# Message passing on one core: 26 dense batches instead of 23, and a GpSimd memset ahead of every gather

## Chip, core and metric

The kernel runs on one core of one Trainium2 chip. The metric is device time in microseconds (us), the median of several executions, and lower is better. One more execution was recorded by the hardware profiler; all durations of single instructions below come from it.

## What is computed

A graph layer on 6250 nodes of 128 features, with 206250 directed edges sorted by destination, three edge types and three node types:

```
h = max(layernorm(x), 0)
src = h[edge_src]
parts = [relu(h)]
for t in range(3):
    msg = relu(src @ W_e[t].T + b_e[t])
    msg = where(edge_type == t, msg, 0)
    parts.append(segment_sum(msg, edge_dst, num_segments=N))
agg = concatenate(parts, axis=1)
updated[n] = agg[n] @ W_n[node_type[n]].T + b_n[node_type[n]]
out = x + updated + h
```

## The kernel before

**Opening.** A table of all messages is made once: for each node and each type the row relu(h W + b), 49 blocks of 128 nodes, written to HBM as `message_table`. TensorE transposes and multiplies, ScalarE normalises, SyncE stores. At the same time VectorE turns the edge lists into keys. `weT` holds the edge weights for this part and is read last by the table's matmuls (L701, L707).

**Two ways to sum the messages.** Edges are sorted by destination, so a run of edges touches a narrow window of destinations. The first E0 edges go by *gathered groups*, the rest by *dense windows*.

*Gathered groups.* A group is 512 edges, four tiles of 128. For each tile GpSimd issues one indirect DMA (L647) that fetches 128 rows of the table into `rows`, which has 6 slots (`SLOTS`). TensorE multiplies each tile with a one-hot matrix made by VectorE (`hot`, L1205) in `gathered` (L763 to L773): four f32 matmuls, eight instructions in the trace. VectorE adds the result to `acc` (L1297 in `add`). Group s may be fetched only when group s-6 has been multiplied: GpSimd waits for `grp_mm` ahead of a group's first gather (L645). The groups are taken from the last to the first (`group_at`).

*Dense windows.* A window is 15 tiles of 128 edges, 1920 edges. No row is fetched for it. VectorE makes one-hot matrices of source block and destination (L1216, L1225, L1230), TensorE multiplies them into counts (`count`, L791), ScalarE copies the counts out of PSUM as f16 (L957), and TensorE multiplies the counts with the whole table, held in SBUF in three bf16 planes of one type (`product`, L807). A batch is two windows and is worked once for each of the three types, so there are NQ = 3 x BATCHES passes. A pass has 6 calls of `count` (46 matmuls), 7 calls of `product` of 7 matmuls of 384 columns each (49), one sum of the three planes (L1318), one transpose (L814) and two adds (L1297). `D_OFF` and `D_WID` say which of the 64 destination columns each of the 15 tiles may touch, and `CUT` divides the 64 columns into 7 pieces of at most 512 PSUM elements, 49 for each column. The widths sum to 112 before, so one window's counts stream 112 x 49 = 5488 columns.

**Order.** With 23 batches there are 46 windows, E0 = 117930, 231 groups (924 gathers) and 69 passes. One step s of the main loop (L835 on TensorE, L1370 on VectorE, L992 on ScalarE) holds one gathered group, at most one finished block, and its share of dense pieces. `dealt` spreads 891 dense pieces evenly over steps 1 to NS-7, weighted by size, and `plan` puts each block's `finish` (L817, the node weights, L829) in the step after its last sum. The six last groups have no dense piece beside them. GpSimd's queue holds nothing but gathers in the loop.

Of the kernel before, what the change touches and what calls it, by code (L numbers as in the profile page):

```python
# [15 lines left out]
TPG = 4  # L16
# [8 lines left out]
PAD_SRC = 2666666  # L25
PAD_TYPE = -T * PAD_SRC

BATCHES = 23
BW = 2
WT = 15  # L30
WE = WT * P
LEAD = 2
SLOTS = 6
OFF = (0, 3, 9, 11)
WID = (8, 8, 7, 9)
WS = 9
MID = 9
WG = 20
D_OFF = (0, 4, 9, 13, 17, 21, 25, 29, 33, 37, 40, 44, 48, 51, 55)
D_WID = (9, 9, 7, 7, 7, 7, 6, 6, 6, 7, 8, 7, 8, 9, 9)  # L40
D_WS = 9
D_MID = 27
D_AT = (0, 7, 12)
ROUND = 12582912.0
SL = 64
CUT = (0, 10, 20, 29, 39, 48, 56, 64)
UNITS = ((0, 1), (2, 3), (4, 5, 6))
OWN = ((0, 1, 2, 3), (5, 6, 7, 8), (10, 11, 12, 13, 14))
CROSS = (4, 9)
# [8 lines left out]
SLOPE = 15.5  # L58
SLACK = 64
AHEAD = 72  # L60


def build(nc, x, src, dst, etype, ntype, w_e, b_e, w_n, b_n, out):
# [9 lines left out]
    TD = T * D  # L73
    NW = BATCHES * BW
    E0 = E - NW * WE
    LR = LEAD + NW
    GD = -(-E0 // GE)
    NS = GD
    SF = E0 // GE
    SR = E0 - SF * GE  # L80
    PIECES = len(CUT) - 1
    NQ = T * BATCHES
    NA = LEFT + NB * P + SL
# [10 lines left out]
    assert HB * max(z - a for a, z in zip(CUT, CUT[1:])) <= 512 and CUT[-1] == SL  # L94
    assert 5 * EW <= T * NA and EW % 4 == 0 and OFF[-1] + WS == WG and D_OFF[-1] + D_WS == SL and T * JT < 2048
    assert LEFT >= D_MID and SLOPE * G * 1.0 <= N and P < GD <= 2 * P
# [51 lines left out]
    def plan(hand):  # L148
        at = {i: s for s in range(D0, D1 + 1) for kind, i in hand[s] if kind == "prod"}
        last = [at[q * MC + MC - 1] for q in range(NQ)]  # L150
        wide_done = [last[NQ - BATCHES + w // BW] + 2 for w in range(NW)]
        ready = [max([s for s in range(NS) if touches(group_at(s), i)] + [wide_done[w] for w in range(NW) if wide_touches(w, i)])
# [46 lines left out]
        return [j for j in range(NB) if FIN[j] == s]  # L199


    SPLIT = (-1, -1, -1, 0, 0, 0, 2)

    def splits_at(s):
        return [m for m in range(MC) if SPLIT[m] == s]
# [2 lines left out]
    def kept_step(k):  # L208
        t, c = divmod(k, MC)
        a, z = (PROD_STEP[t * BATCHES * MC] if t else SPLIT[-1]) + 5, PROD_STEP[((t + 1) * BATCHES - 2) * MC]  # L210
        return a + (z - 6 - a) * c // (MC - 1)

    KEEP = [kept_step(k) for k in range((T - 1) * MC)]
    FETCH = [PROD_STEP[((k // MC + 1) * BATCHES - 1) * MC + k % MC] for k in range((T - 1) * MC)]

# [6 lines left out]
    with ExitStack() as ctx:  # L222
# [3 lines left out]
        def sem(name):  # L226
            return ctx.enter_context(nc.semaphore(name))
# [55 lines left out]
        col_s = sb("col_s", [1, -(-GD // 4) * 4], I32)  # L283
        col_d = sb("col_d", [1, BATCHES, 4], I32)
        flag = sb("flag", [1, 4], I32)
# [15 lines left out]
        weT = sb("weT", [P, TD])  # L301
# [82 lines left out]
        tab_mm = sem("tab_mm")  # L384
        tab_msg = [sem(f"tab_msg{i}") for i in range(UN)]
        tab_out = [sem(f"tab_out{i}") for i in range(MN)]
        landed = [sem(f"landed{i}") for i in range(SLOTS)]
        hot_ok = sem("hot_ok")
        grp_mm = sem("grp_mm")
# [71 lines left out]
        def wide_keys(to, m):  # L461
            n = 2 * TPG
            b = (m - PAIR) // 2
            return (to[:, :, b * n:(b + 1) * n].rearrange("p w (c h) -> p c h w", h=2),
                    psE[m % 2][:, :].rearrange("p (c h w) -> p c h w", h=2, w=HALF)[:, :, :, LEAD:LR])

# [10 lines left out]
        def _(sp):  # L477
# [20 lines left out]
            def dense_tiles(e0):  # L498
                return e0[E0 - LEAD * WE:E].rearrange("(w u j) -> w u j", u=WT, j=P)

# [103 lines left out]
        @block.gpsimd  # L604
        def _(pool):
            pool.iota(iota_p, [[1, P]], base=0, channel_multiplier=0,
                      allow_small_or_imprecise_dtypes=True).then_inc(consts, 1)
            pool.iota(iota_c[:, :], [[0, 1]], base=0, channel_multiplier=1,
                      allow_small_or_imprecise_dtypes=True).then_inc(consts, 1)
            pool.memset(xb[:, NF * D:NB * D], 0.0).then_inc(xpad, 1)  # L610
            pool.memset(e_src[:, GE:EW], PAD_SRC).then_inc(pads, 1)
            pool.memset(e_typ[:, GE:EW], PAD_TYPE).then_inc(pads, 1)
            pool.memset(e_aux, FAR)
            pool.memset(e_dst[:, GE:EW], FAR).then_inc(pads, 1)
            pool.iota(bound[:, 0:SB_], [[4 * P, SB_]], base=0, channel_multiplier=4,
                      allow_small_or_imprecise_dtypes=True).then_inc(consts, 1)
            pool.iota(bound[:, SB_:GB], [[0, 1]], base=E0 // P - LEAD * WT, channel_multiplier=WT,
                      allow_small_or_imprecise_dtypes=True).then_inc(consts, 1)

            pool.iota(iota_j[:, :], [[1, HB * D_WS]], base=1, channel_multiplier=0,  # L620
                      allow_small_or_imprecise_dtypes=True).then_inc(consts, 1)
            pool.iota(iota_l[:, :], [[1, P]], base=1, channel_multiplier=0,
                      allow_small_or_imprecise_dtypes=True).then_inc(consts, 1)

            pool.wait_ge(consts, 6)
            pool.wait_ge(edges_in, 16 * EDGE_LOADS)
            for h in range(2):
                pool.memset(far(e_typ)[h * HALF:h * HALF + LEAD, :], PAD_TYPE).then_inc(lead_ok, 1)
                pool.wait_ge(lead_ok, h + 1)
            for k in range(ZEROES):  # L630
                pool.wait_ge(h_ok, CHUNKS[0] + k + 1)
                a = 5 * EW + k * GE
                pool.memset(flat[:, a:min(a + GE, T * NA)], 0.0).then_inc(acc_zero, 1)
            for done, array in enumerate((1, 0, 3, 2, 4)):
                pool.wait_ge(edge_done, done + 1)
                for k in range(4):
                    a = array * EW + k * EW // 4
                    pool.memset(flat[:, a:a + EW // 4], 0.0).then_inc(acc_zero, 1)

            pool.wait_ge(turn_a, IDX + SB_)  # L640
            for s in range(MN):
                pool.wait_ge(tab_out[s], ROWS_OUT[s])
            for s in range(NS):
                if s >= SLOTS:
                    pool.wait_ge(grp_mm, s - (SLOTS - 1))  # L645
                for u in range(TPG):
                    pool.indirect_dma_start(  # L647
                        out=rows[:, s % SLOTS, u, :], out_offset=None, in_=table_rows,
                        in_offset=bass.IndirectOffsetOnAxis(ap=idx[:, group_at(s), u:u + 1], axis=0),
                    ).then_inc(landed[s % SLOTS], 16)  # L650


            pool.wait_ge(ctl_ok, 1)
            rest = pool.value_load(flag[0:1, 0:1], min_val=0, max_val=1)
            with pool.If(rest > 0):
                pool.wait_ge(d_prod, NQ * MC)
                pool.wait_ge(grp_mm, NS)
                pool.wait_ge(d_build, NQ * BW * PIECES)
                pool.iota(fb_iw, [[1, TD]], base=1, channel_multiplier=0,
                          allow_small_or_imprecise_dtypes=True).then_inc(fb_iota, 1)  # L660
                turns = pool.alloc_register("turns")
                pool.reg_mov(turns, 1)
                with pool.Fori(0, G) as r:
                    pool.wait_ge(fb_go, pool.snap(turns, min_val=1))
                    pool.reg_add(turns, turns, 1)
                    for u in range(TPG):
                        pool.indirect_dma_start(
                            out=rows[:, 0, u, :], out_offset=None, in_=table_rows,
                            in_offset=bass.IndirectOffsetOnAxis(ap=fb_idx[:, u:u + 1], axis=0),
                        ).then_inc(fb_land, 16)  # L670

        @block.tensor
        def _(pe):
# [106 lines left out]
            def count(i):  # L780
                pe.wait_ge(dhot_ok, i + 1)
                for p in UNITS[i % 3]:
# [3 lines left out]
                    low, high = CUT[p], CUT[p + 1]  # L786
                    tiles = [u for u in range(WT) if D_OFF[u] < high and D_OFF[u] + D_WID[u] > low]
                    for u in tiles:
                        a, z = max(D_OFF[u], low), min(D_OFF[u] + D_WID[u], high)
                        rows_hot, cols_hot = hots(i, u)  # L790
                        t = pe.matmul(psB[m % 3][:, HB * (a - low):HB * (z - low)], rows_hot,  # L791
                                      cols_hot[:, HB * (a - D_OFF[u]):HB * (z - D_OFF[u])],
                                      start=(u == tiles[0]), stop=(u == tiles[-1]), skip_group_check=True)
# [249 lines left out]
        def _(dve):  # L1043
# [14 lines left out]
            for h in range(2):  # L1058
                for n in range(WC):
                    u = min(2 * n + h, WT - 1)  # L1060
                    dve.memset(off_v[h * HALF:(h + 1) * HALF, n:n + 1], float(D_OFF[u]))
                    m = dve.memset(wid_v[h * HALF:(h + 1) * HALF, n:n + 1], float(D_WID[u]))
# [175 lines left out]
            def take_low():  # L1238
                dve.wait_ge(turn_t, LOW + 1)
                got = psE[LOW % 2]  # L1240
                dve.tensor_scalar(col_s[:, 0:GD], got[0:1, 0:GD], float(LEFT), None, ALU.add)
                dve.tensor_scalar(col_d[:, :, 0:BW], got[0:1, SB_ * P + LEAD:SB_ * P + LR].rearrange("p (b k) -> p b k", k=BW),
                                  float(LEFT), None, ALU.add).then_inc(turn_d, 1)
# [224 lines left out]
```

## Time and profile before

| | |
|---|---|
| median of 3 runs | 1320.35 us (1319.23 to 1321.12) |
| span of the profiled execution, first to last instruction | 1595.0 us |
| mean granted TensorE clock over that span | 0.927 of full speed |
| TensorE matmul busy | 1392.9 us, 87% |
| VectorE busy | 1114.8 us, 70% |
| GpSimd busy | 920.6 us, 58% |
| ScalarE busy | 584.8 us, 37% |

The profiled execution has no other time than its span; it is 275 us longer than the median of the plain runs. So a row of it gives the duration of an instruction, while the whole span is not the time that is to be forecast. "Busy" counts time in which at least one instruction of the engine is under way. A group's mean of a matmul is its own latency, in which the next ones overlap; rows that merge a run of matmuls show the rate.

### The profile page before, as it was taken

What the parts mean: (1) busy time and instruction counts of PE and PEld (TensorE: products, weight loads), DVE (VectorE), ACT (ScalarE), POOL (GpSimd) and SP (SyncE); (2) the same over time, 40 slices, a digit from 0 to 9 for tenths busy, and PEclk for the clock granted to TensorE, in tenths of its full rate; (3) what the DMA queues carried; (4) which work ended last, traced back from release to release, by engine and by line L of the source; (5) the groups of instructions that cost most, each with busy time, mean ns of one, the idle gap of its engine ahead of it and who ended that gap; (6) DMA issues with size and microseconds to landing.
All of it is one profiled execution on the core that took longest, in us unless ns stands there. A gap on an engine that the chain in (4) does not pass through costs nothing.

```text
span 1595.0 us, 26681 instructions
## 1 busy us (share of the span) xinstructions
PE 1392.9 (87%) x9175; PEld 946.5 (59%) x9175; DVE 1114.8 (70%) x3845; ACT 584.8 (37%) x1165; POOL 920.6 (58%) x979
## 2 busy tenths in 40 slices
PE   7867998998999988898989888988797898888898
PEld 3544665666666656566666566656565565655565
DVE  8786887777878786777777676865565566555542
ACT  6753443433443433343334333432232223222220
POOL 3376666665666665655665565665555565555552
PEclk9978999998999999999999899999998899888989
DMA  9652222122222531222222223321211121111211
GB/s 283 215 136 54 74 72 78 49 74 72 77 50 61 170 88 47 76 60 57 76 79 58 54 65 110 101 54 50 55 45 50 50 52 49 50 47 49 54 46 37
DMA packets 97259, 120.60 MB, mean 76 GB/s; under 512 B 19947, under 2 KB 77170, under 8 KB 97124
## 3 DMA queue, kind: packets, MB, share of 16 engines
q0 software_dynamic: 29568, 60.61, 15.2%
q1 hardware_dynamic: 67078, 58.03, 11.8%
q8 instruction: 75, 1.23, 0.3%
q14 instruction: 60, 0.49, 0.1%
q10 hardware_dynamic: 478, 0.23, 0.0%
HBM read 93.12 MB, written 25.68 MB: 74 GB/s over the span
## 4 chain that ended last, share of the span: by engine, by line
PE 78%; another core or an unknown queue 6%; issue 6%; DVE 6%; ACT 3%; SPq 1%; DMA 0%; DVEq 0%; ACTq 0%
PE ps L807 33%; PE ps L791 23%; PE ps L770 12%; PE ps L829 6%; ACT arena L957 2%; PE ps L826 2%; DVE arena L1216 1%; DVE lhot L1230 1%; PE ps L707 1%; PE ps L814 1%; PE ps L825 1%; DMA acc<-in_dst_dram 0%; DVE work L1323 0%; DVE stats L1088 0%
## 5 line engine op out<-in xcount | busy, mean ns | idle before, releaser
L647 POOL DMA_INDIRECT rows<-message_table,idx x924 | 893.9, 967 | 601.8 <-PE ps L770 239.9
L957 ACT CAST arena<-ps 128x490 f16<-128x490 f32 (+2 forms) x966 | 495.5, 566 | 924.3 <-PE ps L791 585.0
L807 PE MATMUL ps<-mem,arena 128*128 128x384 bf16 x3381 | 659.1, 339 | 12.7 <-DVE mem L1328 6.4
L1216 DVE TENSOR_SCALAR arena<-iota_j,jkey 128x441 bf16<-128x441 f16 (+3 forms) x1794 | 465.8, 324 | 182.8 <-PE ps L791 113.8
L791 PE MATMUL ps<-arena,lhot 128*128 128x294 bf16 (+8 forms) x2622 | 398.2, 284 | 155.4 <-ACT arena L957 78.8
L807 PEld LDWEIGHTS ps<-mem,arena 128*128 128x128 f16 x3381 | 333.6, 103 | 225.8 <-issue 48.0
L791 PEld LDWEIGHTS ps<-arena,lhot 128*128 128x128 bf16 x2622 | 218.8, 102 | 270.7 <-issue 137.8
L1230 DVE TENSOR_TENSOR lhot<-ps,lkey 128x512 bf16<-128x512 f32 (+1 forms) x412 | 297.2, 721 | 0.0
L1297 DVE TENSOR_TENSOR acc<-ps,acc 128x60 f32 (+1 forms) x369 | 80.3, 218 | 267.7 <-PE ps L770 138.0
L770 PEld LDWEIGHTS ps<-onehot,rows 128*128 128x128 f32 x1848 | 250.1, 205 | 18.0 <-issue 8.1
L770 PE MATMUL ps<-onehot,rows 128*128 128x27 f32 x1848 | 244.1, 274 | 4.6 <-DVE acc L1297 4.0
L791 PE MATMUL ps<-jmid,lmid 128*128 128x147 bf16 (+3 forms) x552 | 134.9, 245 | 8.2 <-issue 5.1
L829 PE MATMUL ps<-wnT,acc 128*128 128x384 f32 x294 | 112.3, 521 | 0.4 <-issue 0.2
L829 PEld LDWEIGHTS ps<-wnT,acc 128*128 128x128 f32 x294 | 60.6, 206 | 46.6 <-issue 10.8
L1216 DVE TENSOR_SCALAR jmid<-iota_j,jkey 128x343 bf16<-128x343 f16 x276 | 85.1, 308 | 0.0
L791 PEld LDWEIGHTS ps<-jmid,lmid 128*128 128x128 bf16 x552 | 61.1, 111 | 34.7 <-issue 7.9
L1225 DVE TENSOR_TENSOR lmid<-ps,lkey 128x128 bf16<-128x128 f32 x274 | 76.4, 279 | 0.0
L1205 DVE TENSOR_TENSOR onehot<-ps,key 128x108 f32<-128x108 f32 x231 | 59.2, 256 | 0.0
L1346 DVE SCALAR_TENSOR_TENSOR xr<-ps,mask,xr 128x128 f32<-128x128 f32 x147 | 51.0, 347 | 4.8 <-PE ps L829 1.4
L826 PE MATMUL ps<-wnT,work 128*128 128x384 f32 x98 | 43.7, 528 | 0.4 <-issue 0.4
L707 PE MATMUL ps<-weT,work 128*128 128x384 f32 x96 | 39.5, 493 | 3.4 <-ACT work L906 3.4
L1318 DVE TENSOR_REDUCE slots<-ps 128x128 f32<-128x384 f32 x69 | 37.6, 545 | 0.0
(129 smaller groups left out, 412.6 us busy)
## 6 DMA issues: line engine op xcount, KB each, us to landing
rows<-message_table,idx POOLq DMA_INDIRECT x924
work<-message_table SPq DMA_DIRECT2D x21, 448.0 KB
kept_planes<-work SPq DMA_DIRECT2D x14, 672.0 KB
mem<-kept_planes SPq DMA_DIRECT2D x14, 672.0 KB
message_table<-work SPq DMA_DIRECT2D x25, 192.0 KB, 2.1
message_table<-rows SPq DMA_DIRECT2D x24, 192.0 KB, 2.0
own_hT<-work SPq DMA_DIRECT2D x49, 64.0 KB, 1.8
work<-own_hT SPq DMA_DIRECT2D x49, 64.0 KB
```

Source lines behind the costliest of these rows:

```text
L647: pool.indirect_dma_start(out=rows[:, s % SLOTS, u, :], out_offset=None, in_=table_rows, in_offset=bass.IndirectOffsetOnAxis(ap=idx[:, gro ...
L770: m = pe.matmul(to[:, :, OFF[u]:OFF[u] + WS], rows[:, s % SLOTS, u, :], onehot[:, s % 4, u, :].rearrange("p (t w) -> p t w", t=T), start=( ...
L791: t = pe.matmul(psB[m % 3][:, HB * (a - low):HB * (z - low)], rows_hot, cols_hot[:, HB * (a - D_OFF[u]):HB * (z - D_OFF[u])], start=(u == ...
L807: m = pe.matmul(psQ[q % 2][0:BW * SL, 0:3 * D], counts[q % 2][:, c * MC + e, :], planes[:, c * MC + e, :, :].rearrange("p v d -> p (v d)") ...
L826: pe.matmul(to[:, 0:TD], hT_own[:, j % 4, :], wnT[:, 0, :], start=False, stop=False)
L829: m = pe.matmul(to[:, 0:TD], nodes[:, t, i * P:(i + 1) * P], wnT[:, 1 + t, :], start=False, stop=(t == T - 1))
L957: act.copy(counts[q % 2][:, :, a:a + n], psB[m % 3][:, 0:HB * n].rearrange("p (w h) -> p h w", w=n)).then_inc(d_count, 1)
L1205: dve.tensor_tensor(onehot[:, s % 4, :, :], iota_b, key[:, group_at(s), :].unsqueeze(2).to_broadcast(shape), ALU.is_equal).then_inc(hot_ok, 1)
L1216: dve.tensor_scalar(to, iota_j[:, 0:HB * D_WID[u]], float(t * JT), jkey[:, w, u:u + 1], ALU.add, ALU.is_equal)
L1225: dve.tensor_tensor(lmid[u][:, i // 3 % 2, :], numbers, lkey[:, w, u:u + 1].to_broadcast([P, P]), ALU.is_equal)
L1230: dve.tensor_tensor(lhot[:, at:at + n, :], numbers.unsqueeze(1).to_broadcast(full), lkey[:, w, u:u + n].unsqueeze(2).to_broadcast(full), A ...
L1297: dve.tensor_tensor(there, sums_, there, ALU.add).then_inc(acc_add, 1)
```

## The change

Three batches more: BATCHES goes from 23 to 26, so there are 52 windows, 78 passes, E0 = 106410, 208 groups and 832 gathers. The planner deals 1008 dense pieces over steps 1 to 201 instead of 891 over steps 1 to 224. The tables of widths are adapted (sum 114 instead of 112, one more matmul in each window: 24 instead of 23), `LEAD` pads the windows to 64 rows, and the last split of the planes comes one step earlier. On GpSimd, ahead of each gather but the first, 150 columns of `weT`, which nobody reads any more, are set to zero, and GpSimd waits for the semaphore of that memset.

```diff
-BATCHES = 23
+BATCHES = 26
-LEAD = 2
+LEAD = 12
-D_OFF = (0, 4, 9, 13, 17, 21, 25, 29, 33, 37, 40, 44, 48, 51, 55)
-D_WID = (9, 9, 7, 7, 7, 7, 6, 6, 6, 7, 8, 7, 8, 9, 9)
+D_OFF = (0, 4, 9, 13, 17, 21, 25, 29, 33, 36, 40, 44, 47, 51, 55)
+D_WID = (9, 9, 7, 7, 7, 7, 6, 6, 6, 8, 8, 7, 9, 9, 9)
-CUT = (0, 10, 20, 29, 39, 48, 56, 64)
+CUT = (0, 10, 20, 29, 39, 47, 56, 64)
+PACE = 150
...
-    SPLIT = (-1, -1, -1, 0, 0, 0, 2)
+    SPLIT = (-1, -1, -1, 0, 0, 0, 1)
...
+        paced = sem("paced")
...
                 for u in range(TPG):
+                    if s or u:
+                        pool.memset(weT[:, 0:PACE], 0.0).then_inc(paced, 1)
+                        pool.wait_ge(paced, s * TPG + u)
                     pool.indirect_dma_start(
                         out=rows[:, s % SLOTS, u, :], out_offset=None, in_=table_rows,
```

GpSimd's instructions where the gathers begin, before: the last zeroing of `acc`, the first 24 gathers in a row, then four for each group with a wait for `grp_mm` ahead of the first.

```order
L638 MEMSET acc 128x512 [waits edge_done]
L638 MEMSET acc 128x512 x3
L647 DMA rows<-message_table,idx 128x128 [waits tab_out4,tab_out3,tab_out5,tab_out2,tab_out6,tab_out1,tab_out7,tab_out0,turn_a]
L647 DMA rows<-message_table,idx 128x128 x23
L647 DMA rows<-message_table,idx 128x128 [waits grp_mm]
L647 DMA rows<-message_table,idx 128x128 x3
```

The same place now (L640 and L652 are the lines that were L638 and L647).

```order
L640 MEMSET acc 128x512 [waits edge_done]
L640 MEMSET acc 128x512 x3
L652 DMA rows<-message_table,idx 128x128 [waits tab_out4,tab_out3,tab_out5,tab_out2,tab_out6,tab_out1,tab_out7,tab_out0,turn_a]
L650 MEMSET weT 128x150
L652 DMA rows<-message_table,idx 128x128 [waits paced]
```

Every later gather has its memset ahead of it; from the seventh group on the wait for `grp_mm` stands on the first memset of a group.

TensorE, the third `count` of a window (destination columns 39 to 64) with the products that follow it in the middle of the loop, before: nine count matmuls, then two `product` calls in a row.

```order
L791 MATMUL ps<-jmid,lmid 128x245
L791 MATMUL ps<-arena,lhot 128x392
L791 MATMUL ps<-arena,lhot 128x196
L791 MATMUL ps<-arena,lhot 128x147
L791 MATMUL ps<-arena,lhot 128x392
L791 MATMUL ps<-arena,lhot 128x245
L791 MATMUL ps<-arena,lhot 128x49
L791 MATMUL ps<-arena,lhot 128x196
L791 MATMUL ps<-arena,lhot 128x392
L807 MATMUL ps<-mem,arena 128x384 x14
```

The same call now (L796 was L791, L812 was L807).

```order
L796 MATMUL ps<-jmid,lmid 128x245
L796 MATMUL ps<-arena,lhot 128x343
L796 MATMUL ps<-arena,lhot 128x147
L796 MATMUL ps<-arena,lhot 128x49
L796 MATMUL ps<-arena,lhot 128x196
L796 MATMUL ps<-arena,lhot 128x441
L796 MATMUL ps<-arena,lhot 128x245
L796 MATMUL ps<-arena,lhot 128x49
L796 MATMUL ps<-arena,lhot 128x196
L796 MATMUL ps<-arena,lhot 128x392
L812 MATMUL ps<-mem,arena 128x384 x7
```

There are ten count matmuls in this call instead of nine, with 49 more columns in all. The number of `product` calls behind it depends on the step; in the kernel as a whole they go from 483 to 546.

## Rows read from the trace of the kernel before

**Rows 1.** Page, busy time of the engines; then span and mean granted clock.

```profile
PE 1392.9 (87%) x9175; PEld 946.5 (59%) x9175; DVE 1114.8 (70%) x3845; ACT 584.8 (37%) x1165; POOL 920.6 (58%) x979
...
core 0: 1595.0 us, clock 0.927
```

**Rows 2.** Page, chain that ended last, shares of the span.

```profile
PE 78%; another core or an unknown queue 6%; issue 6%; DVE 6%; ACT 3%; SPq 1%; DMA 0%; DVEq 0%; ACTq 0%
PE ps L807 33%; PE ps L791 23%; PE ps L770 12%; PE ps L829 6%; ACT arena L957 2%; PE ps L826 2%; DVE arena L1216 1%; DVE lhot L1230 1%; PE ps L707 1%; PE ps L814 1%; PE ps L825 1%; DMA acc<-in_dst_dram 0%; DVE work L1323 0%; DVE stats L1088 0%
```

**Rows 3.** Stretches: length, busy PE, PEld, DVE, ACT, POOL, clock, DMA, GB/s.

```profile
0.00:80.00 80.00, 64.18 (x276) 34.67 (x276) 63.43 (x244) 55.57 (x160) 28.04 (x57) 0.99 0.82 249
80.00:1593.00 1513.00, 1328.76 (x8900) 911.85 (x8899) 1051.31 (x3602) 529.22 (x1006) 892.53 (x923) 0.92 0.25 66
```

**Rows 4.** Page, TensorE's groups: count | busy us, mean ns | idle before.

```profile
L807 PE MATMUL ps<-mem,arena 128*128 128x384 bf16 x3381 | 659.1, 339 | 12.7 <-DVE mem L1328 6.4
...
L791 PE MATMUL ps<-arena,lhot 128*128 128x294 bf16 (+8 forms) x2622 | 398.2, 284 | 155.4 <-ACT arena L957 78.8
...
L770 PE MATMUL ps<-onehot,rows 128*128 128x27 f32 x1848 | 244.1, 274 | 4.6 <-DVE acc L1297 4.0
L791 PE MATMUL ps<-jmid,lmid 128*128 128x147 bf16 (+3 forms) x552 | 134.9, 245 | 8.2 <-issue 5.1
```

**Rows 5.** Timeline near the end, TensorE: start us, length us, instruction.

```profile
1561.18 4.71 PE L807 MATMUL ps<-mem,arena 128*128 128x384 bf16 x28
...
1565.72 0.97 PE L770 MATMUL ps<-onehot,rows 128*128 128x27 f32 x8
...
1570.63 1.75 PE L770 MATMUL ps<-onehot,rows 128*128 128x27 f32 x8
...
1588.10 0.97 PE L770 MATMUL ps<-onehot,rows 128*128 128x27 f32 x8
```

**Rows 6.** The gathers' line L647: durations min/median/max, first and last start; idle before.

```profile
L647 POOL DMA_INDIRECT rows<-message_table,idx x924 | 893.9, 967 | 601.8 <-PE ps L770 239.9 <-issue 225.8 <-remote 129.5
...
L647 POOL DMA_INDIRECT rows<-message_table,idx x924: 938/944/2772, 78.3 to 1566.5; - x185
...
  issue: 225.8, 737
```

**Rows 7.** Timeline, GpSimd in the middle of the loop.

```profile
813.20 0.94 POOL L647 DMA_INDIRECT rows<-message_table,idx  x1 [1.14 <-remote]
814.44 0.94 POOL L647 DMA_INDIRECT rows<-message_table,idx  x1 [0.30 <-issue]
815.69 0.94 POOL L647 DMA_INDIRECT rows<-message_table,idx  x1 [0.30 <-issue]
816.93 0.94 POOL L647 DMA_INDIRECT rows<-message_table,idx  x1 [0.30 <-issue]
819.38 0.94 POOL L647 DMA_INDIRECT rows<-message_table,idx  x1 [1.51 <-remote]
```

**Rows 8.** Timeline of the opening: GpSimd's memsets and one VectorE instruction beside them.

```profile
21.75 1.94 POOL L628 MEMSET acc<- 2x1024 int32 x2 [15.28 <-DMA acc<-in_dst_dram]
...
43.04 0.23 POOL L633 MEMSET acc<- 128x160 f32 x1 [0.78 <-ACT work L898]
43.22 2.47 POOL L638 MEMSET acc<- 128x512 f32 x4
...
64.66 1.91 POOL L638 MEMSET acc<- 128x512 f32 x4 [14.07 <-DVEq L1259]
...
43.47 0.82 DVE L1183 TENSOR_SCALAR mem<-acc 128x1024 int32<-128x1024 int32 x1
```

**Rows 9.** VectorE's column one-hots, the same columns as Rows 4.

```profile
L1216 DVE TENSOR_SCALAR arena<-iota_j,jkey 128x441 bf16<-128x441 f16 (+3 forms) x1794 | 465.8, 324 | 182.8 <-PE ps L791 113.8
L1216 DVE TENSOR_SCALAR jmid<-iota_j,jkey 128x343 bf16<-128x343 f16 x276 | 85.1, 308 | 0.0
```

## The prediction

> **What bounds the kernel now.** I read four views, in this order: the engines' totals, the chain of work that ended last, the stretches, and then the timelines of TensorE and GpSimd.
>
> The totals put TensorE first with 1392.9 of 1595.0 us [rows 1], and the chain gives it 78%, nearly all of it in the dense products, the counts and the gathered groups [rows 2]. But 1392.9 us of matmuls do not fit into a plain run of 1320.35 us, so the profiled execution has to be brought to the plain one first. Its mean granted clock is 0.927, that is 14.6% of the span at 1.2 GHz and the rest at 2.4 GHz; the same eight instructions of a gathered group take 0.97 us at the one and 1.75 us at the other [rows 5]. Were all of it at 2.4 GHz, 1595.0 x 0.927 = 1478.6 us would be left. TensorE is idle for 1595.0 - 1392.9 = 202.1 us, of which 15.8 us lie in the first 80 us, which belong to loads and keys [rows 3]. The largest piece of the rest, 155.4 us ahead of the count matmuls, is put down to ScalarE's copies for 78.8 us and for the other half to nothing that binds [rows 4]. Taken off whole, the idle time of the loop leaves 1478.6 - 186.3 x 0.927 = 1306 us. This is within 15 us of the median of 1320.35. So I read a plain run as TensorE in a nearly unbroken stream at 2.4 GHz, and the 275 us between span and median as half-clock stretches and gaps that the profiled execution has and a plain one mostly hasn't. That is inferred from a sum and not seen.
>
> GpSimd is the second candidate. A gather takes 0.944 us in the median and 0.967 us in the mean [rows 6], and between two of them lie 0.30 us that no one else ends (225.8 us in 737 cases [rows 6]). So four gathers in a row start 1.25 us apart, and then GpSimd waits for `grp_mm`, 1.1 to 1.5 us in place of the 0.30 us [rows 7]. Run without waits its period is 0.967 + 0.306 = 1.273 us. The first gather starts at 78.3 us, after the table is written, and 27.5 us lie between the end of the last and the end of the span. Its own floor is therefore 78.3 + 924 x 1.273 + 27.5 = 1282 us. In a plain run of 1320 us it has under 40 us to spare. VectorE has 1114.8 us, ScalarE 584.8 us [rows 1].
>
> **The change part by part.**
>
> *Nine more passes on TensorE.* The rate comes from a run of 28 products at full clock: 4.71 us / 28 = 0.168 us for 384 columns, 0.438 ns a column [rows 5]. One pass before: 49 x 0.168 = 8.24 us of products and 2 x 5488 columns x 0.438 ns = 4.81 us of counts, 13.05 us; after, with 5586 columns a window, 8.24 + 4.89 = 13.13 us. All passes: 78 x 13.13 - 69 x 13.05 = 1024 - 900 = +124 us. The nine transposes and their f32 weights add about 9 x 0.3 = 3 us. These are on the engine that sets the end.
>
> *23 fewer groups on TensorE.* 23 x 0.97 = -22 us [rows 5]. The finishes stay 49. Net on TensorE +104 us: 1320 + 104 = **1424 us** if nothing else comes in between. By the busy times of the groups instead, (659.1 + 398.2 + 134.9) / 69 = 17.3 us a pass and 244.1 / 231 = 1.06 us a group [rows 4], it would be 9 x 17.3 - 23 x 1.06 = +131 us, 1451 us; those times hold half-clock stretches and count overlaps twice, so I take the lower end and keep the upper for the range.
>
> *92 fewer gathers on GpSimd.* 92 x 1.273 = -117 us, on an engine that was the second bound.
>
> *831 memsets with waits on GpSimd.* No memset stands beside a gather before, so the cost is bounded. A memset of 160 columns took 0.23 us [rows 8], so 150 columns take about 0.22 us. The price of GpSimd's wait for its own semaphore is seen where two memsets of 0.94 us with such a wait took 1.94 us together: 0.06 us [rows 8]. At best the memset runs wholly in the 0.30 us gap behind a gather, and the period stays 1.273 us. At worst the gap appears on both sides of it: 1.273 + 0.22 + 0.06 + 0.30 = 1.85 us. Between them, the memset starts after the gap and the gather right behind the semaphore: 1.55 us. I take this one, since in the trace a gather that had waited for `grp_mm` started at once and the gap stood only between instructions that followed each other without a wait [rows 7].
>
> *Memset against VectorE.* Four memsets that take 1.91 us alone took 2.47 us when a TENSOR_SCALAR of VectorE, SBUF to SBUF, lay in their time (43.47 to 44.29 us) [rows 8]. In the loop VectorE's L1216 is of that kind and busy for 465.8 + 85.1 = 551 us of 1513 us, 36% [rows 3, 9], in runs of four or five. A memset that meets one waits about half of 0.27 us if it gets in after that instruction (0.36 x 0.13 = 0.05 us on average), or half of a run of 1.2 us if it does not (0.22 us). The gathers themselves show little of it, their mean is only 0.023 us over their median [rows 6], so I take 0.09 us. The period becomes 1.273 + 0.22 + 0.06 + 0.09 = 1.643 us.
>
> The Trainium skill (SBUF — State Buffer, Who interferes with whom) says that GpSimd and a VectorE instruction in a two-port mode take one exclusive lock, and the one that comes second waits for the whole instruction. The row at 43.22 us agrees: 0.56 us more. By the strict reading, with the lock kept through a run, the memset's wait would be the 0.22 us above and the floor below would be 108 us later.
>
> *GpSimd's new floor.* If it bounds the loop, nothing is prefetched at the end, and behind the last gather come one group and its finish, some 10 us, the last 7 of them as from the last group's start at 1588.10 us to the end [rows 5]. 78.3 + 832 x 1.643 + 10 = **1455 us**. Against TensorE's 1424 us this is later. The wait stands ahead of the gather, so all that is queued behind it on GpSimd is the next gathers; the one who waits for them is TensorE in `gathered`, and behind it in TensorE's queue stand all dense pieces of the step, so a late group holds back dense work too. Six slots bridge a few late groups, not a rate that is too low.
>
> *The rest.* VectorE's loop work grows at most by 78/69: 1051.3 x 78/69 = 1188 us, with 63 us of opening 1252 us. Memsets that hold L1216 back add at most 0.36 x 831 x 0.22 = 66 us: 1318 us. ScalarE: 529.2 x 78/69 + 55.6 = 654 us. Both stay below 1424 us and cost nothing. The tables' new widths are in the count term. The earlier split of the planes moves one transfer and four copies by a step near the loop's start: nothing, as the run-ahead of the gathers covers it.
>
> **The rivals.**
>
> *TensorE bounds, GpSimd keeps up.* The memset hides in the gap, period 1.27 to 1.55 us, GpSimd's floor 1145 to 1378 us. Time 1424 us, from 1405 (the margin of 15 us above gone) to 1451. For it: GpSimd's 0.30 us is otherwise unused. Against it: the wait makes memset and gather a chain.
>
> *The gap appears twice, or VectorE's lock holds through whole runs.* Period 1.77 to 1.85 us and more; 78.3 + 832 x 1.77 + 10 = 1561 us, with 1.85 us 1627 us. TensorE would be idle for over 130 us, and idle stretches are where rows at 1.2 GHz appear. For it: the one row on contention cost 0.56 us. Against it: gathers barely show any.
>
> *Not slower: the gathers bounded the plain runs already.* If a gather's period there were (1320 - 106) / 924 = 1.314 us, TensorE's 1306 us would be overstated and the 92 gathers would be worth -121 us. With the memset in the gap the time would be 1320 - 121 = 1199 us for GpSimd. It is faster than before as long as the memset adds under 121 / 832 = 0.145 us to a period, and TensorE has over 104 us to spare. Against it: GpSimd waits for TensorE in nearly every step of the trace [rows 6], and the columns alone need their time.
>
> **How the numbers follow.** GpSimd as the bound with a period of 1.55 to 1.70 us (1424 to 1505 us): 0.38. TensorE as the bound, 1405 to 1451 us: 0.34. The heavy memset, over 1505 us: 0.23, a fifth of it beyond 1600 us. Not slower: 0.05. The forecast is the first, 1455 us. The range 1400 to 1600 us leaves out the not-slower case and the tail. The measurement can tell 0.2%, about 3 us, from no change. Faster 0.04, same 0.01, slower 0.95.
>
> **What would show it.** In the profile after: gathers that start 1.5 to 1.7 us apart with a memset of about 0.22 us between them, and no wait of GpSimd for `grp_mm` in the middle of the loop; TensorE's L775 rows with idle time that a gather ends; busy TensorE up by roughly 100 to 130 us. If GpSimd still waits for L775 in most steps, TensorE bounds and the time is near 1424 us. A period of 1.8 us or more shows the second gap or the lock. The prediction is wrong at the root if the sum that brings the profiled execution to the plain one is wrong, above all if a plain run has slack on TensorE.

## The result, and the profile after

The changed kernel takes 1451.51 us (median of 4 runs, 1449.39 to 1452.02) against 1320.73 us before: ratio 1.0987, 95% interval 1.0971 to 1.1002. It is slower by 131 us. The forecast was 1455 us.

The profile of the changed kernel spans 1447.6 us in an execution of 1449.39 us. The profile of before that stands ahead of the prediction comes from an unusually long execution; a second profile of the same kernel (run e3 below) spans 1318.2 us, and all comparisons from here on use that one. First the engines and the chain of the changed kernel (page, busy us and share of the span, then the chain by engine and by line).

```profile
PE 1390.1 (96%) x10011; PEld 969.3 (67%) x10011; DVE 1260.6 (87%) x4186; ACT 652.6 (45%) x1291; POOL 1040.7 (72%) x1718
...
PE 75%; DVE 19%; ACT 2%; issue 2%; DMA 1%; DVEq 0%; POOL 0%; SPq 0%; ACTq 0%; POOLq 0%
PE ps L812 33%; PE ps L796 20%; PE ps L775 10%; DVE arena L1221 8%; PE ps L834 7%; DVE lhot L1235 4%; PE ps L831 2%; DVE jmid L1221 1%; PE ps L712 1%; DVE lmid L1230 1%; DMA own_hT<-work 1%; ACT arena L962 1%; DVE work L1338 1%; DVE acc L1302 1%; DVE xr L1351 1%
```

TensorE is busy for 96% of the span. GpSimd has 0% of the chain, where the forecast wanted it in charge. What is new against [rows 2] is VectorE with 19%, about half of it the column one-hots (L1221, which was L1216). Now GpSimd itself, in the middle of the loop (timeline of GpSimd alone: start us, length us, instruction, idle before it and who ended it); this answers to [rows 7].

```profile
804.55 0.26 POOL L650 MEMSET weT<- 128x150 f32 x1 [0.69 <-PE ps L775]
805.08 0.95 POOL L652 DMA_INDIRECT rows<-message_table,idx  x1 [0.27 <-POOL weT L650]
806.03 0.26 POOL L650 MEMSET weT<- 128x150 f32 x1
806.56 0.95 POOL L652 DMA_INDIRECT rows<-message_table,idx  x1 [0.27 <-POOL weT L650]
807.51 0.24 POOL L650 MEMSET weT<- 128x150 f32 x1
```

The memset starts at the very end of a gather: the gap of 0.30 us that stood between two gathers is gone. Between the memset and the gather that waits for it lie 0.27 us. So the period is 0.95 + 0.24 + 0.27 = 1.46 us in a plain case. The memset at 804.55 us, the first of its group, still waited 0.69 us for `grp_mm`. Over the whole kernel (groups of GpSimd: count | busy us, mean ns | idle before, releaser; then one of its waits: us in total, times, longest) the rows that answer to [rows 6] are these:

```profile
L652 POOL DMA_INDIRECT rows<-message_table,idx x832 | 807.4, 970 | 242.9 <-POOL weT L650 222.9
L650 POOL MEMSET weT<- 128x150 f32 x831 | 206.6, 249 | 93.0 <-PE ps L775 91.6
...
POOL weT L650 <- PE ps L775: 91.6, 112, 2.9
```

(807.4 + 206.6 + 242.9 - 6.9) / 832 = 1.502 us a gather, the 6.9 us being the wait for the table ahead of the first. GpSimd waits 91.6 us for TensorE's groups, in 112 of the 202 groups that can wait: it has about that much to spare.

### The profile page after: what moved, and what is told of

The parts are those of the page before. It is cut to its first block, busy times and chain, and to the rows that moved or that the text cites. A ratio compares the mean times of both kernels' runs of the same rounds, so it can differ in the third digit from the quotient of the medians.

```text
span 1447.6 us, 29610 instructions
## 1 busy us (share of the span) xinstructions
PE 1390.1 (96%) x10011; PEld 969.3 (67%) x10011; DVE 1260.6 (87%) x4186; ACT 652.6 (45%) x1291; POOL 1040.7 (72%) x1718
## 4 chain that ended last, share of the span: by engine, by line
PE 75%; DVE 19%; ACT 2%; issue 2%; DMA 1%; DVEq 0%; POOL 0%; SPq 0%; ACTq 0%; POOLq 0%
PE ps L812 33%; PE ps L796 20%; PE ps L775 10%; DVE arena L1221 8%; PE ps L834 7%; DVE lhot L1235 4%; PE ps L831 2%; DVE jmid L1221 1%; PE ps L712 1%; DVE lmid L1230 1%; DMA own_hT<-work 1%; ACT arena L962 1%; DVE work L1338 1%; DVE acc L1302 1%; DVE xr L1351 1%
## 5 line engine op out<-in xcount | busy, mean ns | idle before, releaser
L652 POOL DMA_INDIRECT rows<-message_table,idx x832 | 807.4, 970 | 242.9 <-POOL weT L650 222.9
L962 ACT CAST arena<-ps 128x490 f16<-128x490 f32 (+2 forms) x1092 | 563.0, 588 | 682.6 <-PE ps L796 681.7
L812 PE MATMUL ps<-mem,arena 128*128 128x384 bf16 x3822 | 700.4, 326 | 5.2 <-ACT arena L962 4.5
L1221 DVE TENSOR_SCALAR arena<-iota_j,jkey 128x441 bf16<-128x441 f16 (+3 forms) x2028 | 572.2, 345 | 86.3 <-PE ps L796 85.3
L812 PEld LDWEIGHTS ps<-mem,arena 128*128 128x128 f16 x3822 | 364.8, 99 | 221.2 <-issue 7.7
L796 PE MATMUL ps<-arena,lhot 128*128 128x294 bf16 (+8 forms) x3120 | 409.6, 269 | 17.1 <-ACT arena L962 14.7
L1235 DVE TENSOR_TENSOR lhot<-ps,lkey 128x512 bf16<-128x512 f32 (+1 forms) x466 | 334.9, 719 | 0.0
L796 PEld LDWEIGHTS ps<-arena,lhot 128*128 128x128 bf16 x3120 | 247.8, 98 | 109.4 <-issue 13.4
L650 POOL MEMSET weT<- 128x150 f32 x831 | 206.6, 249 | 93.0 <-PE ps L775 91.6
L775 PEld LDWEIGHTS ps<-onehot,rows 128*128 128x128 f32 x1664 | 208.8, 193 | 15.4 <-issue 7.2
L775 PE MATMUL ps<-onehot,rows 128*128 128x27 f32 x1664 | 205.4, 264 | 6.0 <-DVE acc L1302 5.8
L796 PE MATMUL ps<-jmid,lmid 128*128 128x147 bf16 x624 | 151.6, 243 | 6.2 <-DVE lhot L1235 6.2
L1221 DVE TENSOR_SCALAR jmid<-iota_j,jkey 128x343 bf16<-128x343 f16 (+1 forms) x312 | 99.0, 317 | 0.0
L796 PEld LDWEIGHTS ps<-jmid,lmid 128*128 128x128 bf16 x624 | 65.8, 105 | 34.6 <-DVE lhot L1235 7.3
```

The source lines that it names most:

```text
L650: pool.memset(weT[:, 0:PACE], 0.0).then_inc(paced, 1)
L652: pool.indirect_dma_start(out=rows[:, s % SLOTS, u, :], out_offset=None, in_=table_rows, in_offset=bass.IndirectOffsetOnAxis(ap=idx[:, gro ...
L775: m = pe.matmul(to[:, :, OFF[u]:OFF[u] + WS], rows[:, s % SLOTS, u, :], onehot[:, s % 4, u, :].rearrange("p (t w) -> p t w", t=T), start=( ...
L812: m = pe.matmul(psQ[q % 2][0:BW * SL, 0:3 * D], counts[q % 2][:, c * MC + e, :], planes[:, c * MC + e, :, :].rearrange("p v d -> p (v d)") ...
L962: act.copy(counts[q % 2][:, :, a:a + n], psB[m % 3][:, 0:HB * n].rearrange("p (w h) -> p h w", w=n)).then_inc(d_count, 1)
L1221: dve.tensor_scalar(to, iota_j[:, 0:HB * D_WID[u]], float(t * JT), jkey[:, w, u:u + 1], ALU.add, ALU.is_equal)
```

## Experiments

### First set: each half of the change alone, the kernel before once more, and a longer memset

**e1_batches_only**: 26 batches, no memset.

```diff
-                    if s or u:
-                        pool.memset(weT[:, 0:PACE], 0.0).then_inc(paced, 1)
-                        pool.wait_ge(paced, s * TPG + u)
```

> The changed kernel (26 batches, 208 groups) without memset and wait. Theory A: TensorE bounds the changed kernel and GpSimd's period of 1.50 us keeps up. Then nothing changes: 1440 to 1452 us. Theory B, as recorded: GpSimd's paced gathers bound it. Then the time falls to TensorE's own, 1424 us. Theory C: the memsets cost through VectorE, whose column one-hots wait for them (its busy time rose by 146 us, not by the share of passes alone). Then also 1420 to 1435 us, but with L1216's counterpart shorter in the trace.

Measured: 1435.88 us, ratio 1.0863 (1.0843 to 1.0883). So 115 of the 131 us come from the batches and about 16 us from the pace. The first theory, that the pace costs nothing, falls. The time also lies 12 us above the 1424 us that the forecast gave TensorE alone, and 1 us above the third theory's band, whose sign is there: the column one-hots are shorter, 324 ns against 345 ns in the mean.

**e2_pace_only**: 23 batches, with the memset of 150 columns and the wait.

```diff
+PACE = 150
...
+                    if s or u:
+                        pool.memset(weT[:, 0:PACE], 0.0).then_inc(paced, 1)
+                        pool.wait_ge(paced, s * TPG + u)
```

> The kernel before (23 batches, 231 groups) with a memset of 150 columns and a wait ahead of every gather but the first. GpSimd's floor by the measured period of 1.50 us is 80 + 924 x 1.50 + 22 = 1488 us. Theory A (the slower of TensorE and GpSimd sets the time): 1480 to 1495 us, GpSimd without waits for grp_mm. If gathers have slack and the memset is hidden as in the changed kernel: 1320 us.

Measured: 1473.5 us, ratio 1.114 (1.112 to 1.116). The same memsets that cost 16 us with 26 batches cost 151 us with 23. The time lies 6.5 us below the expected band: the floor was estimated 15 us too high, chiefly because with GpSimd in charge only some 9 us lie behind the last gather, not 22. The page's chain and GpSimd's groups (same columns as above) show who sets the time:

```profile
POOL 75%; issue 17%; PE 4%; DMA 1%; ACT 1%; DVE 1%; SPq 1%; POOLq 0%; ACTq 0%; DVEq 0%
...
L652 POOL DMA_INDIRECT rows<-message_table,idx x924 | 894.6, 968 | 268.8 <-POOL weT L650 247.6
L650 POOL MEMSET weT<- 128x150 f32 x923 | 225.5, 244 | 0.9
```

There is no wait for `grp_mm` left, and 924 periods of (894.6 + 225.5 + 268.8 + 0.9 - 6.5) / 924 = 1.497 us make 1383 of the 1473.5 us. Behind the table (80 us) they leave about 10 us for the end.

**e3_before_again**: the kernel before, unchanged.

> The kernel before, unchanged, profiled once more. The recorded prediction read the 275 us between profiled span and plain median as half-clock stretches and gaps that a plain run has not. If so, an execution with a span near 1319 us shows a granted clock near 1.0, TensorE busy for over 95% of it and GpSimd waiting for grp_mm a few tens of us in all. If the span is 1595 us again, the profiler itself stretches this kernel.

Measured: 1320.04 us (one run), span 1318.2 us, mean granted clock 0.991. The page's engines, then the stretch from 280 to 480 us (length, busy PE, PEld, DVE, ACT, POOL, clock, DMA, GB/s), then GpSimd's waits (us in total, times, longest):

```profile
PE 1282.9 (97%) x9175; PEld 909.0 (69%) x9175; DVE 1105.3 (84%) x3845; ACT 573.3 (43%) x1165; POOL 935.2 (71%) x979
...
280.00:480.00 200.00, 199.77 (x1514) 143.75 (x1513) 179.90 (x624) 90.83 (x178) 152.16 (x157) 1.00 0.34 97
...
POOL rows L647 <- issue: 254.9, 834, 0.5
...
POOL rows L647 <- PE ps L770: 53.2, 89, 1.3
```

This is what the forecast had inferred for a plain run: TensorE almost without a gap at full clock, and GpSimd with 53 us of waits instead of the 370 us of the long execution. Where it does not wait, a gather and the gap behind it take 908.5 / 924 + 254.9 / 834 = 1.29 us in the mean.

**e4_pace_384**: the changed kernel with a longer memset.

```diff
-PACE = 150
+PACE = 384
```

> The changed kernel with 384 columns in each memset instead of 150. At 0.83 ns a column (0.52 us for 512, 0.23 us for 160) the period grows by 0.20 us to 1.70 us and GpSimd's floor is 80 + 832 x 1.70 + 20 = 1514 us. Theory A: GpSimd now bounds, 1505 to 1520 us, and its waits for grp_mm vanish from the loop. If the pace only delays VectorE (theory C), the time grows by the memsets' longer hold on it, 60 us or less.

Measured: 1595.35 us, ratio 1.2055 (1.1992 to 1.2118), 80 us above the expected floor of GpSimd and with a different engine in front. It is also 144 us above the changed kernel, where the third theory had allowed 60 us or less: neither band was met. The page's chain, VectorE's column one-hots and GpSimd's memsets:

```profile
DVE 45%; POOL 25%; PE 18%; issue 9%; ACT 1%; DVEq 1%; DMA 1%; SPq 0%; POOLq 0%; ACTq 0%
...
L1221 DVE TENSOR_SCALAR arena<-iota_j,jkey 128x441 bf16<-128x441 f16 (+3 forms) x2028 | 757.0, 436 | 37.7 <-PE ps L796 37.3
...
L650 POOL MEMSET weT<- 128x384 f32 x831 | 369.5, 445 | 97.4 <-PE ps L775 95.6
```

GpSimd's period is (798.8 + 369.5 + 242.8 - 6.9) / 832 = 1.69 us as expected, its floor some 1495 us, but it waits 95.6 us for TensorE. In front is VectorE, busy for 1464.3 of 1595.5 us (92%): a column one-hot takes 0.436 us in the mean, 0.324 us without a pace (e1). The timeline shows it (start, length; the last line is the fourth of the five one-hots in a view of its own):

```profile
800.48 0.43 POOL L650 MEMSET weT<- 128x384 f32 x1
800.55 2.17 DVE L1221 TENSOR_SCALAR arena<-iota_j,jkey 128x392 bf16<-128x392 f16 x5
...
802.13 0.45 POOL L650 MEMSET weT<- 128x384 f32 x1
...
804.13 1.00 DVE L1221 TENSOR_SCALAR arena<-iota_j,jkey 128x441 bf16<-128x441 f16 x4
...
801.41 0.82 DVE L1221 TENSOR_SCALAR arena<-iota_j,jkey 128x441 bf16<-128x441 f16 x1
```

Five one-hots beside two memsets take 2.17 us; four that meet only the last 0.10 us of one (803.80 to 804.23 us) take 1.00 us. So the third theory, that the pace costs through VectorE, came to the front, with a larger effect than it had allowed for.

### Second set: the memset's length against the wait

**f1_pace_1col**: the wait stays, the memset writes one column.

```diff
-PACE = 150
+PACE = 1
```

> The changed kernel with 1 column in each memset instead of 150; the wait stays. Theory C (the 15.6 us of the pace come through VectorE, whose column one-hots are held back while a memset writes): a memset of about 0.1 us holds nothing back, so the time falls to that of the 26 batches alone, 1434 to 1438 us, and L1221 is as short as without a pace (about 0.32 us in the mean instead of 0.345). Theory D (they come through later gathers): the period is still longer than without a pace, and half or more of the 15.6 us stay, 1442 us or more.

Measured: 1439.0 us, ratio 1.0893 (1.0869 to 1.0917). It is 1 us above theory C's band and 3 us below theory D's. The intervals of this run and of e1 overlap, so the remainder of some 3 us is not settled; of the 16 us some 12 us are gone, and the one-hots take 326 ns, as theory C had said.

**f4_memset_no_wait**: the memset of 150 columns stays, the gather no longer waits for it.

```diff
-                        pool.memset(weT[:, 0:PACE], 0.0).then_inc(paced, 1)
-                        pool.wait_ge(paced, s * TPG + u)
+                        n = s * TPG + u
+                        if n > 2:
+                            pool.wait_ge(paced, n - 2)
+                        pool.memset(weT[:, n % 2 * PACE:(n % 2 + 1) * PACE], 0.0).then_inc(paced, 1)
```

> The changed kernel, with the memset of 150 columns ahead of each gather but without the gather's wait for it: the memsets alternate between two ranges of weT and each waits only for the last but one. It tells what the wait costs. If memset and gather are chained by the wait alone, the period falls from 1.47 us to about 1.25 us. In the time, theory C says that the memsets cost what they cost with the wait, 1448 to 1453 us; theory D says 1436 us.

Measured: 1448.5 us, ratio 1.0958 (1.0935 to 1.0981). The period is (818.4 + 212.2 + 139.2 - 6.6) / 832 = 1.40 us, not the 1.25 us expected: the gap ahead of the gather shrinks from 0.27 to 0.16 us and no further. So the wait itself is worth only 0.11 us; the other 0.16 us lie between a memset and a gather without it. GpSimd now waits 178.4 us for TensorE, twice as long as in the changed kernel, and the time is the same within 3 us. Theory C's band was met and theory D's 1436 us was not: earlier gathers are worth next to nothing, the memset's writing is what costs. The column one-hots of e1, of f1 and of f4, in this order, say the same (groups of VectorE; the line moves with the edit). The changed kernel has 572.2 us there, mean 345 ns:

```profile
L1218 DVE TENSOR_SCALAR arena<-iota_j,jkey 128x441 bf16<-128x441 f16 (+3 forms) x2028 | 527.9, 324 | 110.0 <-PE ps L793 109.0
```

```profile
L1221 DVE TENSOR_SCALAR arena<-iota_j,jkey 128x441 bf16<-128x441 f16 (+3 forms) x2028 | 533.2, 326 | 110.2 <-PE ps L796 109.4
```

```profile
L1223 DVE TENSOR_SCALAR arena<-iota_j,jkey 128x441 bf16<-128x441 f16 (+3 forms) x2028 | 562.8, 341 | 91.8 <-PE ps L798 90.8
```

**f2_pace_1col_23**: as f1, with 23 batches.

```diff
-PACE = 150
+PACE = 1
```

(against e2_pace_only)

> The kernel before (23 batches) with a memset of 1 column and a wait ahead of every gather. GpSimd's period becomes 0.97 + 0.11 + 0.27 = 1.35 us instead of 1.26 us, its floor 80 + 924 x 1.35 + 15 = 1342 us. The slower of the two engines sets the time: 1338 to 1350 us, with GpSimd's waits for grp_mm (53 us in all before) gone. If a few per cent on GpSimd stay hidden: 1322 us.

Measured: 1374.26 us, ratio 1.0404 (1.0382 to 1.0426), above the expected 1338 to 1350 us. The mechanism held, since GpSimd leads the chain with 67% and never waits for `grp_mm`; the period was 1.38 us, not 1.35 us, because each of its three parts is a little longer in the mean than in a plain case, the gather 0.975 us, the memset 0.123 us and the gap between them 0.284 us: (900.9 + 113.8 + 268.7 + 1.1 - 6.7) / 924 = 1.383 us. 81 + 1278 + 9 = 1368 us is the span of the profile (1367.7 us).

**f3_22_batches**: one batch less than before, no pace.

```diff
-BATCHES = 23
+BATCHES = 22
-LEAD = 2
+LEAD = 4
```

> The kernel before with 22 batches instead of 23 (66 passes, 238 groups, 952 gathers; LEAD 4), no pace. TensorE loses 3 passes of 12.8 us and gains 7 groups of 0.97 us: 1320 - 38 + 7 = 1289 us. GpSimd has 28 gathers more: 80 + 952 x 1.28 + 15 = 1314 us. If the slower sets the time: 1310 to 1322 us, GpSimd without waits for grp_mm. If TensorE alone bounds: 1289 us.

Measured: 1311.81 us, ratio 0.992 (0.9901 to 0.9938). This kernel is 0.8% faster than the kernel before, as expected. The page's chain and GpSimd's group:

```profile
POOL 58%; PE 19%; issue 18%; DMA 2%; DVE 1%; ACT 1%; SPq 0%; POOLq 0%; ACTq 0%; DVEq 0%
...
L647 POOL DMA_INDIRECT rows<-message_table,idx x952 | 933.6, 981 | 296.5 <-issue 288.8
```

TensorE's busy time falls to 1264.9 us, and GpSimd is in charge with 952 periods of (933.6 + 288.8) / 952 = 1.284 us. The two cross between 22 and 23 batches, and the larger of them sets the time on both sides. Fewer than 22 batches were not run.

### Third set: lateness without writing, and the shortest period

**g1_three_small**: three memsets of one column, each waited for, in place of the one of 150.

```diff
-                        pool.memset(weT[:, 0:PACE], 0.0).then_inc(paced, 1)
-                        pool.wait_ge(paced, s * TPG + u)
+                        for k in range(3):
+                            pool.memset(weT[:, 0:1], 0.0).then_inc(paced, 1)
+                            pool.wait_ge(paced, 3 * (s * TPG + u - 1) + k + 1)
```

> The changed kernel with three memsets of 1 column, each waited for, in place of the one of 150. The gathers come about as late as with 384 columns (period about 1.38 + 2 x 0.17 = 1.72 us against 1.69 us measured there), but the memsets write next to nothing. If the 1595 us with 384 columns came through VectorE (theory C), this kernel stands at GpSimd's floor alone, 80 + 832 x 1.72 + 10 = 1521 us (1500 to 1540 us), and L1221 keeps its 0.325 us. If they came through the lateness of the gathers: 1590 us or more.

Measured: 1553.79 us, ratio 1.1761 (1.1742 to 1.1781), between the two bands that had been written down. The profile decides (chain; VectorE's one-hots; GpSimd's gathers and memsets):

```profile
POOL 74%; issue 20%; PE 3%; DMA 1%; ACT 1%; DVE 0%; SPq 0%; POOLq 0%; ACTq 0%; DVEq 0%
...
L1222 DVE TENSOR_SCALAR arena<-iota_j,jkey 128x441 bf16<-128x441 f16 (+3 forms) x2028 | 530.1, 326 | 172.3 <-PE ps L797 170.8
...
L653 POOL DMA_INDIRECT rows<-message_table,idx x832 | 807.2, 970 | 242.7 <-POOL weT L651 223.0
L651 POOL MEMSET weT<- 128x1 f32 x2493 | 317.4, 127 | 96.4
```

The period is (807.2 + 317.4 + 242.7 + 96.4 - 7) / 832 = 1.751 us, 0.06 us longer than with 384 columns, and yet the kernel is 42 us faster. 81 + 1457 + 12 = 1550 us is the whole span: GpSimd alone sets it, and the one-hots keep their 0.326 us. With 384 columns GpSimd's own floor was 1495 us and the time 1595 us, so 100 us of that came from what the memsets do to VectorE, with all that follows from it, a granted TensorE clock of 0.955 instead of 0.990 among it. Theory C stands; the expected 1521 us missed by the period, as for f2.

**g2_22_small_no_wait**: 22 batches, with a memset of one column that no gather waits for.

```diff
+                    n = s * TPG + u
+                    if n:
+                        if n > 2:
+                            pool.wait_ge(paced, n - 2)
+                        pool.memset(weT[:, n % 2:n % 2 + 1], 0.0).then_inc(paced, 1)
```

(against f3_22_batches)

> 22 batches, and ahead of each gather a memset of 1 column that the gather does not wait for. With 150 columns and no wait the gap between memset and gather was 0.16 us, and none stood ahead of the memset, where two gathers in a row have 0.30 us between them. With a memset of 0.11 us the period would be 0.95 + 0.11 + 0.16 = 1.22 us instead of 1.28 us, and GpSimd's floor 80 + 952 x 1.25 + 10 = 1280 us. TensorE's own time would then set the end: 1285 to 1300 us. If the gap of 0.30 us is the least between two gathers whatever stands there: 1312 us or a little more.

Measured: 1309.72 us, ratio 0.9901 (0.9884 to 0.9917), which overlaps with f3. The gathers stay 1.25 us apart (timeline of GpSimd):

```profile
801.02 0.15 POOL L652 MEMSET weT<- 128x1 f32 x1
801.34 0.95 POOL L653 DMA_INDIRECT rows<-message_table,idx  x1 [0.17 <-issue]
802.28 0.12 POOL L652 MEMSET weT<- 128x1 f32 x1
802.59 0.95 POOL L653 DMA_INDIRECT rows<-message_table,idx  x1 [0.19 <-issue]
```

So the 0.30 us behind a gather are no idle time that a reordering wins back, but something that a short memset can lie in.

## Why the prediction came out right in the sum and only in part by its steps

**The bridge from the profiled to the plain run held.** The forecast took half-clock stretches and gaps out of the long span and came to 1306 us, with TensorE in a nearly unbroken stream. The second profile shows it: 1318.2 us, TensorE 97%, clock 0.991.

**TensorE's term held almost exactly.** The forecast was +104 us net. Busy time goes from 1282.9 us (e3) to 1387.7 us (e1), +104.8 us. What was missing on this side is time in which TensorE is idle, below.

**The step that failed is the choice between the bounds.** The forecast put GpSimd's period at 1.643 us and so its floor at 1455 us, above TensorE's 1424 us. It was 1.502 us, floor 81 + 1250 + some 10 = 1341 us. The error lies in one term: the memset was placed behind the gap of 0.30 us (the 1.55 us case), while it lies in the place of that gap, and 0.27 us appear behind it, where the gather had been taken to start right behind the semaphore, at a price of 0.06 us read from two memsets [rows 8]. Of the 0.27 us, 0.16 us stand there without a wait too (f4), so the wait costs 0.11 us. Together that is 0.24 + 0.27 - 0.30 = 0.21 us in a period, not the forecast's 0.22 + 0.06 + 0.09 = 0.37 us. The 1455 us thus met the 1451.5 us by luck, for a reason that was not there. What happened is nearest to the first rival, "TensorE bounds, GpSimd keeps up", to which the forecast gave 0.34. Its 1424 us is 27 us short of the measurement, and its upper end of 1451 us comes close by luck too: it was summed from busy times that hold half-clock stretches, and the plain runs have hardly any (clock 0.99).

**What was missing is VectorE.** The forecast gave VectorE 1318 us at most, below TensorE, and put its cost at nothing. The bound on its busy time held (1260.6 us), but the conclusion did not: here VectorE, which may run three calls of `count` ahead, holds TensorE back although its busy time is the smaller. TensorE's idle time goes with it by stretch (length, busy PE, PEld, DVE, ...; first without the pace (e1), then the changed kernel; the last line of each is TensorE's largest wait over the whole kernel: us in total, times, longest):

```profile
280.00:480.00 200.00, 197.51 (x1516) 140.78 (x1515) 183.06 (x627) 97.96 (x186) 120.05 (x122) 1.00 0.24 66
...
1080.00:1280.00 200.00, 200.00 (x1422) 140.72 (x1421) 160.60 (x562) 77.40 (x150) 122.28 (x128) 1.00 0.22 56
...
PE ps L793 <- ACT arena L959: 10.3, 10, 2.4
```

```profile
280.00:480.00 200.00, 194.78 (x1493) 138.44 (x1492) 186.96 (x617) 95.78 (x181) 147.00 (x241) 1.00 0.25 68
...
1080.00:1280.00 200.00, 199.16 (x1414) 140.03 (x1412) 165.99 (x556) 75.86 (x147) 151.78 (x254) 1.00 0.22 57
...
PE ps L796 <- ACT arena L962: 14.7, 10, 3.0
```

Where VectorE is busy for 187 of 200 us, TensorE loses 5.2 us; where for 166 us, 0.8 us. The busy share alone does not decide: in e3 180 us of VectorE leave TensorE 0.2 us idle, in e1 183 us leave 2.5 us. TensorE's waits end with ScalarE's copies of the counts, and ScalarE in turn waits for counts; that VectorE stands behind them is read from the page's chain, which gives it 6% in e3, 12% in e1 and in f1, 19% in the changed kernel and 21% in f4. The whole sum, from spans and TensorE's busy times, is:

| | span | TensorE busy | TensorE idle | column one-hots, mean |
|---|---|---|---|---|
| 23 batches (e3) | 1318.2 us | 1282.9 us | 35.3 us | 0.323 us |
| 26 batches (e1) | 1433.2 us | 1387.7 us | 45.5 us | 0.324 us |
| 26 batches, paced | 1447.6 us | 1390.1 us | 57.5 us | 0.345 us |

That is 105 us of work, 10 us of idle time with the three batches more, and 14 us from the pace, 12 us of them idle time. That the 10 us come through VectorE was not tested by a run of its own; that the pace's do is shown by f1, f4, e4 and g1.

**The contention had the right place and mostly the wrong direction.** The forecast let the memset wait for VectorE (0.09 us) and bounded the other way at 66 us of busy time, put at nothing in the time. The memset's mean is 0.249 us against a least of 0.223 us, so it waits at most 0.03 us. VectorE's one-hots grow by (572.2 + 99.0) - (527.9 + 95.7) = 47.6 us, 0.057 us for each memset. The Trainium skill (SBUF — State Buffer, Who interferes with whom) has it that whichever of the two starts first holds the shared pair for its whole instruction. The row of five one-hots in 2.17 us (e4) agrees only in part. The first of them, recorded 0.07 us behind a memset's start, takes 0.48 us, where 0.32 us is the mean without a pace (e1). But the fourth takes 0.82 us though it is recorded 0.72 us ahead of the second memset, and that memset takes 0.45 us, hardly more than the 0.43 us of the first; by the rule the memset should have been the one to wait. So the recorded starts do not settle which of the two comes first. What the runs show is the total: the writing of the memsets lengthens the one-hots. Nor does a row show the forecast's stricter reading, a lock kept through a whole run of one-hots.

**The not-slower rival** needed a plain run in which GpSimd bounds and TensorE has over 100 us to spare. TensorE was idle for 35 us (e3), and GpSimd waited for it.

## What to carry to other kernels

Work out the period of each engine's repeated piece and compare the sums: below and above the crossing the same edit costs 16 us or 151 us (1.2% or 11%). Before moving work off an engine, see which engine pays for each unit: a batch of dense windows costs 38 us net where TensorE bounds (115 / 3) and relieves GpSimd of some 39 us (92 / 3 gathers of 1.284 us), so it pays only up to the crossing, here 22 batches of those that were run. An instruction that only passes time is not free if its writing holds up another engine's instructions: with 150 columns it cost 16 us here, with one column some 3 us, which is not clear of the noise.

## What the runs showed of the hardware that was not expected

- Two gathers by indirect DMA of 128 rows start 1.25 us apart at the least (the shortest distance is 1.245 or 1.246 us in e1, e3, f3 and g2), though one lasts 0.95 us; a memset of one column in between changes nothing (g2), one of 150 columns without a wait makes the mean period 1.40 us (f4).
- Between GpSimd's memset and a gather that waits for it lie 0.27 us, 0.16 us if the gather does not wait (f4); ahead of another memset that waits it is some 0.05 us (three chained memsets in 0.43 us, g1).
- Memsets of 150 columns lengthen VectorE's TENSOR_SCALAR instructions by 6% in the mean, those of 384 columns by 35% (324, 345 and 436 ns), while the memsets themselves lose at most 0.03 us each.
